# A tower kernel with routed experts: scatters of the first and last token lists, dummy fills and the first row normalisations are placed elsewhere

## The diff under test

- The first list's 32 scatters were dealt 9, 9, 9 and 5 behind the B and C of chunks 11, 12, 13 and 14. Now 4 stand in front of the store of chunk 11 and 9, 9 and 10 behind the B and C of chunks 11, 12 and 13. The slots that they need (`route_slots(0)` on VectorE) are computed earlier in the same chunk period, in front of the normalisation.
- SyncE loads the rows of blocks 0 to 3 first and then the weights of blocks 0 to 2.
- ScalarE normalises blocks 0, 1 and 2 in front of the B, C and z of the last chunk (before: 0 and 1 in front, 2 and 3 after the last decay), and blocks 3, 4 and 5 behind the first Gelu.
- The last list's 13 scatters follow the store of block 8 instead of block 10; the six fills go out three each at blocks 17 and 18 instead of two each at 18, 19 and 20.

```diff
--- before.py
+++ after.py
@@ -353,10 +353,11 @@
                 if c == G - 1:
                     sp.wait_ge(s_ring_used, (SLOTS + 1) * G)
                     batch_there(0)
+                    for a in range(4):
+                        load_rows(a)
                     for a in range(NW):
-                        load_rows(a)
                         load_weights(a)
-                    for a in range(NW, NXB[0]):
+                    for a in range(4, NXB[0]):
                         load_rows(a)
 
             for b in range(1, LAST + 2):
@@ -365,8 +366,8 @@
                 for a in range(max(BASE[b - 1], NW), end):
                     if b > 1 and a + 3 < end:
                         load_rows(a + 3)
-                    if b == LAST and a >= end - 3:
-                        for e in range(2 * (a - end + 3), 2 * (a - end + 4)):
+                    if b == LAST and end - 4 <= a < end - 2:
+                        for e in range(3 * (a - end + 4), 3 * (a - end + 5)):
                             fill_tail(e)
                     load_weights(a)
                 if b <= LAST:
@@ -723,6 +724,9 @@
 
             log_exp_tables()
             setup()
+
+            NORMED = 3
+
             def expert_step(a):
                 if 2 <= a < NXT:
                     xp_out(a)
@@ -733,7 +737,11 @@
                         act.wait_ge(s_dn, b - 1)
                     nc.scalar.activation(hid[:, b % 2, :, :], ps_up[:, :].rearrange("p (c f) -> p c f", c=4),
                                          ACT.Gelu).then_inc(s_hid, 1)
-                norm_rows(a + NN)
+                if a == 1:
+                    for n in range(NORMED, NN + 1):
+                        norm_rows(n)
+                if a >= 1:
+                    norm_rows(a + NN)
                 if 2 <= a <= NXT + 1:
                     b = a - 2
                     act.wait_ge(s_dn, b + 1)
@@ -769,16 +777,14 @@
             silu(G - 1)
             log_exp_tables()
             copy_rows(G - 3)
-            norm_rows(0)
-            norm_rows(1)
+            for a in range(3):
+                norm_rows(a)
             bc_and_z(G - 1)
             route_exp(1)
             xp_out(0)
             xp_out(1)
             decay(G - 1)
             gelu_tables()
-            norm_rows(2)
-            norm_rows(3)
             for a in range(0, 5):
                 expert_step(a)
             class_columns(G - 2)
@@ -1134,6 +1140,7 @@
                     route_mask(0)
                 if c == ROUTE_AT + 1:
                     route_gate(0)
+                    route_slots(0)
                 if c == ROUTE_AT + 2:
                     route_list(0)
                 if live(c - 1):
@@ -1150,8 +1157,6 @@
                     softplus(c - 1)
                 if live(c - 3):
                     stats(c - 3)
-                if c == ROUTE_AT + 1:
-                    route_slots(0)
             evacuate(G - 1)
             outputs(G - 3)
             normalise(G - 1)
@@ -1247,14 +1252,16 @@
 
 
             first_rows = list(range(*BATCH[0]))
-            deal = [0, 9, 18, 27, len(first_rows)]
+            deal = [4, 13, 22, len(first_rows)]
             for k in range(G):
+                if k == ROUTE_AT:
+                    pool.wait_ge(s_slots, 1)
+                    for t in first_rows[:deal[0]]:
+                        scatter(0, t)
                 store_bc(k)
                 spread_b(k)
                 spread_c(k)
-                if k == ROUTE_AT:
-                    pool.wait_ge(s_slots, 1)
-                if ROUTE_AT <= k < ROUTE_AT + 4:
+                if ROUTE_AT <= k < ROUTE_AT + 3:
                     for t in first_rows[deal[k - ROUTE_AT]:deal[k - ROUTE_AT + 1]]:
                         scatter(0, t)
             for b in range(1, LAST):
@@ -1263,7 +1270,7 @@
                     scatter(b, t)
             for a in range(NXT):
                 store(a)
-                if a == 10:
+                if a == 8:
                     pool.wait_ge(s_slots, LAST + 1)
                     for t in range(*BATCH[LAST]):
                         scatter(LAST, t)
```

## What the kernel has to compute

```python
h = tokens(x, W, b, class_token) * pos_embed           # [128, 65, 128]
h = h + selective_scan_block(_layernorm(h))            # conv, silu, scan over 65 tokens, out projection
n = _layernorm(h)
probs = softmax(n @ w_gating); idx = argmax(probs)     # 6 experts
gate = p1 / (p1 + p2 + EPS)                            # best and second best
xn = layernorm(n) * gamma
out = h + gate * (gelu(xn @ w1[idx]) @ w2[idx])
```

## Where the time went without the edit

| | before |
|---|---|
| time, median of 3 | 590.42 us |
| time of the profiled execution | 587.1 us |
| span in the profile | 585.3 us |
| TensorE matmuls busy | 529.7 us (91%) |
| VectorE busy | 383.1 us (65%) |
| ScalarE busy | 260.7 us (45%) |
| GpSimd busy | 234.1 us (40%) |
| granted TensorE clock, whole span | 0.958 |
| granted clock 380 to 404 us, between the two parts | 0.50 |
| granted clock 422 to 487 us | 1.00 |
| granted clock 487 to 501 us, in front of the last list | 0.88 |

### Profiler output for the unedited kernel

One profiled execution on the slowest core, in us unless ns is written; L12 is line 12 of the kernel. 1 busy time (PEld: TensorE's weight loads), 2 busy tenths in 40 slices (PEclk: granted clock), 3 DMA queues, 4 the chain that ended last, 5 costly groups with the idle time before them and its releaser, 6 DMA issues.

```text
span 585.3 us, 7275 instructions
## 1 busy us (share of the span) xinstructions
PE 529.7 (91%) x1961; PEld 300.0 (51%) x1961; DVE 383.1 (65%) x811; ACT 260.7 (45%) x517; POOL 234.1 (40%) x289
## 2 busy tenths in 40 slices
PE   5799999999999999999989799657999897999980
PEld 2334444444444434434434244335788786888870
DVE  1122889989889879889998798969774632233220
ACT  0115454544444445445344353557544543444530
POOL 0003023113113023023064758618877777544452
PEclk9899999999999999999999899956999999999996
DMA  8968997897897997997978886457556678777620
GB/s 339 370 216 279 380 348 276 325 334 276 324 345 269 328 350 247 352 331 262 338 291 263 300 265 232 164 153 257 162 174 184 186 209 201 224 208 197 183 75 0
DMA packets 54761, 149.48 MB, mean 255 GB/s; under 512 B 12720, under 2 KB 25235, under 8 KB 50624
## 3 DMA queue, kind: packets, MB, share of 16 engines
q1 hardware_dynamic: 38320, 103.75, 53.8%
q0 software_dynamic: 15264, 43.50, 20.7%
q10 hardware_dynamic: 1136, 1.76, 0.8%
HBM read 138.58 MB, written 11.10 MB: 256 GB/s over the span
## 4 chain that ended last, share of the span: by engine, by line
PE 61%; POOL 9%; issue 8%; DVE 7%; DMA 6%; ACT 2%; DVEq 2%; SPq 2%; ACTq 1%; POOLq 0%
PE ps L391 29%; PE ps_up L535 9%; PE ps L547 9%; POOL expert_scratch L1207 6%; DMA par<-late 3%; DVEq L806 2%; POOL bcr L1234 2%; DMA bc_scratch<-bcs 2%; PE ps_up L442 2%; PE ps L485 2%; PE ps L477 2%; PE ps_up L437 2%; PE ps L520 1%; PE ps L405 1%; PE ps L463 1%
## 5 line engine op out<-in xcount | busy, mean ns | idle before, releaser
L391 PE MATMUL ps<-ring,wt 128*128 128x512 f32 x576 | 270.1, 609 | 6.0 <-DMA wt<-w_main 6.0
L391 PEld LDWEIGHTS ps<-ring,wt 128*128 128x128 f32 x576 | 105.6, 193 | 129.5 <-issue 122.6
L1225 POOL DMA_DIRECT2D bc_scratch<-bcs x16 | 8.7, 543 | 229.4 <-ACT bcs L664 229.4
L1215 POOL DMA_INDIRECT tokens_out<-ys,ring x76 | 74.0, 973 | 48.3 <-DVE ys L1118 31.2
L1207 POOL DMA_INDIRECT expert_scratch<-hrow,slot x65 | 83.0, 1277 | 22.4 <-issue 19.2
L1234 POOL DMA_DIRECT2D bcr<-bc_scratch x128 | 68.2, 563 | 40.9 <-DMA bc_scratch<-bcs 40.8
L535 PE MATMUL ps_up<-wt,ring 128*128 128x256 f32 x304 | 76.9, 399 | 4.5 <-ACT ring L734 2.4
L1118 DVE SCALAR_TENSOR_TENSOR ys<-ps,ring 128x128 f32<-128x128 f32 x76 | 23.1, 345 | 76.9 <-PE ps L558 76.6
L925 DVE TENSOR_TENSOR_SCAN dB<-dA,dB 128x2080 f32<-128x2080 f32 x16 | 71.9, 4492 | 1.5
L547 PE MATMUL ps<-ring 128*128 128x256 f32 x304 | 72.3, 381 | 0.3 <-ACT wt L742 0.3
L679 ACT ACTIVATE dA<-delta,acol 128x256 f32<-128x256 f32 x128 | 52.8, 495 | 33.0 <-DVE delta L937 33.0
(11 more groups left out here) (168 smaller groups left out, 523.3 us busy)
## 6 DMA issues: line engine op xcount, KB each, us to landing
ring<-x_main SPq DMA_DIRECT2D x96, 768.0 KB, 6.0
bcr<-bc_scratch POOLq DMA_DIRECT2D x128, 260.0 KB, 6.8
ring<-w SPq DMA_DIRECT2D x76, 256.0 KB, 3.1
ring<-expert_scratch SPq DMA_DIRECT2D x38, 138.0 KB, 2.9
ring_rem<-x_rem SPq DMA_DIRECT2D x16, 96.0 KB, 10.0
tokens_out<-ys,ring POOLq DMA_INDIRECT x76, 3.1
wt<-w_main ACTq DMA_DIRECT2D x6, 192.0 KB, 9.3
expert_scratch<-hrow,slot POOLq DMA_INDIRECT x65, 4.9
```

The source lines that it names most:

```text
L391: m = pe.matmul(psT[c % 2][:, :], wt[:, t, :], ring[:, t // SK, (t % SK) * CW:(t % SK + 1) * CW], start=(t == 0 and c % 2 == 0), stop=last)
L1215: nc.gpsimd.indirect_dma_start(out=out.rearrange("b l d -> (b l) d"), out_offset=bass.IndirectOffsetOnAxis(ap=x[:, O_TK:O_TK + 1].bitcast( ...
```

## On the chip

The edit saved 1.3% of the run time.

The kernel after the change takes 584.27 us (median of 5 runs, 582.88 to 584.86) against 591.44 us (588.5 to 594.43) for the kernel before beside it: ratio 0.9869, 95% interval 0.9823 to 0.9914. It is faster by 1.3%. Timed once more with other kernels of this study it came to 0.992 (0.9886 to 0.9954), so the gain is between half a per cent and one and three quarters, most likely about 1%.

The account below looks back on a forecast made before the run. The prediction took the kernel, around the change, to be bound by two hand-overs, not throughput. About 4 us from each summed to about 8 us of 590.4, giving 582.5 us, range 577 to 589 us.

Parts of the forecast that it names:

- the first hand-over: Front part to expert blocks: ScalarE waits for block 1's rows before the last B and C; 4 of 4.5 us gained.
- the image ring: Before the first row loads: with scatters moved, only the ring, free at 372.5 us, was to hold these loads.
- B and C start 2.5 us sooner: Last chunk on ScalarE: rows of blocks 0 to 2 land by about 380 us, so B and C start earlier.
- The tenth scatter behind chunk 13: End of the first list's scatters: issued about 1.3 us after the third group's end at 366.3 us.
- The scalings taken from in front of the Gelu: ScalarE before the first Gelu: removing five scalings of 2.02 us was to give 2 us more.
- 4 of 4.5 us are kept: First hand-over: VectorE's scans follow the same chain, so 4 of the 4.5 us gained were to remain.
- The second hand-over: Before the last list: earlier fills and scatters close TensorE's 3.10 us wait and save most of 1.7 us of clock; about 4.
- The last list's scatters about 1.5 us earlier: Last list: scatters about 1.5 us earlier, together with fills a block earlier, were to close the wait.
- slack for the stores of blocks 9 and 10: Expert blocks: stores 9 and 10, held back by the change, were said to have slack.
- The four scatters in front of chunk 11's store: Chunk 11 on GpSimd: the four were to fit in the wait for B and C and cost nothing.
- The way to the other side: Chunks 11 to 14: earlier slots and four scatters delay VectorE and GpSimd 1 to 2 us each, ending at about 592 us.

## Review

### Why the prediction was right, and where steps of it were not

The prediction was 582.5 us and faster by over 1%, half of the gain from each of two hand-overs: the one from the front part to the expert blocks, and the one to the last list of tokens. The time is 584.27 us, 1.3% less than before, and 0.8% less when timed again. Main cause, at the first hand-over: the scatters of the first list now end before chunk 14's store, at 372.2 us, where they ran behind its B and C until 382.6 us; so ScalarE no longer waits for the first expert blocks' rows in front of the last B, C and z, and the scalings of later blocks no longer stand in front of the first Gelu. With the first hand-over's edits alone the kernel gained 0.5% (ratio 0.9948, 0.9928 to 0.9968), 3.1 us; its profile shows the third up projection 4.9 us sooner after the last centring, and a fall of TensorE's clock at 454 us that takes 1.7 us of it back. Times below called "after the last centring" count from the start of TensorE's centring matmuls of the last chunk, the same work in every kernel.

- *The loads of the first rows would be held only until TensorE is done with the image ring, the rows of blocks 0 to 2 land by about 380 us, and B and C start 2.5 us sooner.* Right in kind and size: the four row loads went out from 374.9 us, ScalarE met none of them as a wait, and B and C started 389.91 - 375.56 = 14.4 us after the last centring instead of 391.37 - 374.21 = 17.2, that is 2.8 us sooner. The tenth scatter behind chunk 13 took 4.21 us where 1.3 were reckoned and held back the store of chunk 14's B and C until 372.16 us; no engine waited for them. In the profile of the first hand-over's edits alone the scatters ended at 374.6 us, well behind the ring (372.6 us), and the loads went out only from 377.0 us; ScalarE met no wait there either. So the loads were not held by the ring alone, and it cost nothing. The rows of the third block that are now scaled in front of B and C do cost a little: TensorE had B, C and z ready at 389.1 us and ScalarE took them at 389.91 us.
- *The scalings taken from in front of the Gelu give 2 us more; VectorE's scans follow the same chain, so 4 of 4.5 us are kept.* The size is near, the reason for what is lost is another. The first Gelu came 5.1 us sooner (23.0 against 28.1 us after the last centring), and 3.7 us reached the third up projection in the profile of the whole change. What is missing went to TensorE's clock: the second up and first down projection took 3.75 and 3.07 us there, against 3.49 and 1.89 before; the granted clock was 0.50 over the first and 0.59 over the second, against 0.55 and 1.00 before. A second profile of the whole change is the same (3.75 and 2.97 us, 3.8 us sooner). With the first hand-over's edits alone, and with the whole change but for the moved fills, they took 2.84 and 2.74, and 2.92 and 2.67 us, and the third up projection came 4.9 us sooner. The Trainium skill, page "TensorE: Matmul & The Clock Gate", section "What's actually happening", has two clocks, 1.2 and 2.4 GHz, and a default of the lower one for an idle array. The trace agrees with the two levels: 0.50 granted between 380 and 400 us in the kernel before and 1.00 from 410 to 456 us.
- *The second hand-over would give 4 us: six fills a block earlier, and the scatters too, close the wait in front of the last list.* This is the term that was mis-sized. Its profile gave 1.9 us, and timed runs gave nothing that can be resolved: with the last list's edits alone the ratio to the kernel before was 1.0036 (0.9998 to 1.0073), and the whole change without the moved fills was as fast as with them (584.1 and 586.3 us). The step that failed is that fills a block earlier would close the wait. They stand in SyncE's queue in front of the weights of blocks 17 and 18: each group of three holds it for about 3.6 us of a block's 3.9, so TensorE now waits 0.82 and 1.40 us for those weights. In front of the rows of block 21 it still waits 1.11 us, but no longer for fills or scatters: in the kernel before, SyncE waited 2.7 us for the fills to land before it loaded these rows; after the change its only wait from 476 to 500 us is one of 3.6 us for a down projection of TensorE that frees the buffer of block 20's weights, behind which the row load stands in the queue, and the late weights of block 18 delay that projection. So fills still earlier would not by themselves free these row loads; another order of the queue was not tried. The price was to be read from the queue: a fill needs 1.2 us there, of which 0.4 is the issue and most of the rest the load of its row number.
- *The last list's scatters about 1.5 us earlier, and slack for the stores of blocks 9 and 10.* Right: GpSimd idled 5.83 us behind the store of block 8 until the slots were there, and began 1.9 us sooner than before, 0.7 of it through the earlier expert blocks. No gated sum (the step that hands a block to its store) waited for a store. That the earlier scatters gave time is not shown: with the fills as before they left the wait at 3.27 us.
- *The four scatters in front of chunk 11's store fit in the wait for B and C and cost nothing.* They cost nothing, but they did not quite fit: they ran from 288.9 to 295.9 us, the fourth taking 2.78 us, while ScalarE had B and C ready at 294.4 us, so the store went out about 1.2 us late. No later chunk felt it: the last centring came 1.35 us later than before, and 1.28 us of this were there at the first chunk. The way to the other side, 1 to 2 us lost in each of chunks 11 to 14, did not come about.

That the sum came out near the time, 7.2 us against 8, is in part luck: half of it stood on the second hand-over, for which the timed runs show nothing, and the kernel before scatters by more than the difference. In the second set of runs the whole change gained 4.7 us (0.992), the first hand-over's 3.1 us and little more. To what the remaining 1.6 to 4.1 us belong, the runs do not resolve.

The row loads read what the scatters wrote, and the kernel lets SyncE wait until all 32 scatters of the first list have landed; in the kernel before, this wait took 34.0 us and the first row load went out at 385.0 us. The Trainium skill, page "DMA: Bandwidth & Descriptors", section "Two DMAs through the same engine are not ordered", says that a DMA which reads what an earlier one wrote has to be issued behind a wait on the earlier one's completion. By that rule the chain cannot be shortened by queueing both in order; the kernel is built by it, and what would happen otherwise no run here shows.

### What to carry to other kernels

When a queue that works strictly in order holds a wait for data, look for what stands behind it that has no need of the data: here the last B, C and z stood behind the row scalings of two blocks, and the Gelu behind those of three. Make the producer early enough or move the consumer back: in the profiles both together brought the third up projection 4.9 us forward, the earlier scatters alone 1.7 us and the moved scalings and loads alone 2.8 us; in time they gave 3.1, 2.7 and 2.1 us, too near to each other to tell apart. An issue that is moved forward in such a queue delays what it overtakes: count its time in the issuing queue, not only the time it lands, before closing one wait with another. And where executions of a kernel scatter by several us, price an edit of one or two by runs of that edit alone, as one profile of each can have either sign.

### What the runs showed that I had not expected

- The granted clock fell at 454 to 458 us in all five profiles with the first list's scatters moved and in none of the three without (up and down projection behind each other 5.6 us in sum against 3.9; over 456 to 462 us the granted clock was 0.72 after the change and 1.00 before). The waits directly in front were the same in all eight, 1.3 and 0.55 us. So the waits directly in front do not say whether the clock falls; what else does, these runs leave open.
- The two profiles that show the whole 4.9 us (the first hand-over's edits alone, and the whole change but for the moved fills) also ran one chunk period in front of it 1.6 us shorter: 23.0 us from the centring of chunk 13 to that of chunk 14, against 24.6 to 24.7 us in the six others. This lies outside the measured stretch; why these two differ from the two profiles of the whole change, the runs leave open.
- Indirect scatters of 128 rows mostly take 0.96 us of GpSimd, but single ones 1.9 to 5.2 us (4.21 at 367.96 us, 5.15 at 398.63 us in the kernel after). A place that has room for the median may be overrun.
- The kernels differ in how much their executions scatter: 583.8 to 586.9 us over 12 runs with the first hand-over's part alone, 585.8 to 594.4 us over 10 with the last list's part alone, 580.7 to 588.6 us over 11 of the whole change, 584.7 to 593.4 us over 33 of the kernel before. The cause was not found.
